# Graph attention with layer norm on 8 cores: new entity pieces, a later gate on the adjacency loads, and a tail split between VectorE and GpSimd

**Profiler page.** The page is one execution under the profiler, slowest core; times in us unless marked ns, Lnnn a source line. Parts: engine busy times, 40 slices in busy tenths (PEclk is TensorE's granted clock), DMA queues, the critical chain, the costliest instruction groups (busy, mean ns, idle before and its releaser), DMA issues.

```text
span 70.1 us, 889 instructions; the slowest of 8 cores (69.0 to 70.4 us)
## 1 busy us (share of the span) xinstructions
PE 55.8 (80%) x218; PEld 20.9 (30%) x218; DVE 51.2 (73%) x119; ACT 45.5 (65%) x121; POOL 30.9 (44%) x37
## 2 busy tenths in 40 slices
PE   3750696799998999999998899999999999960000
PEld 1040220315352344333332343253333334430000
DVE  3040369794079996999999987999999749169850
ACT  0700382083495998999868969458979999950120
POOL 5099600000000007991997980089689995100000
PEclk9999999999999999999999999999999999999955
DMA  0799999999999999999600000000000000000002
GB/s 0 128 191 173 198 197 150 175 175 168 169 178 151 159 154 161 159 178 180 119 16 0 0 0 0 0 0 0 0 5 0 0 0 0 0 0 0 0 0 75
DMA packets 2180, 5.71 MB, mean 81 GB/s; under 512 B 320, under 2 KB 704, under 8 KB 2176
## 3 DMA queue, kind: packets, MB, share of 16 engines
q0 software_dynamic: 1152, 4.19, 37.4%
q1 hardware_dynamic: 800, 1.21, 7.9%
q10 hardware_dynamic: 224, 0.26, 2.3%
HBM read 9.73 MB, written 0.13 MB: 141 GB/s over the span
## 4 chain that ended last, share of the span: by engine, by line
DVE 40%; ACT 18%; issue 14%; PE 12%; DMA 11%; SPq 2%; DVEq 0%; ACTq 0%
DVE z L478 12%; DMA ent<-ent_rows 11%; ACT prob L636 9%; DVE wall L343 4%; DVE m_wall L383 4%; PE numer L798 3%; ACT scaled L592 3%; DVE m_row L362 3%; PE absent L735 3%; PE turned L685 2%; DVE ent_wa L329 2%; DVE s L335 2%; ACT thermo L558 2%; ACT prob L613 2%; PE numer L780 2%
## 5 line engine op out<-in xcount | busy, mean ns | idle before, releaser
L305 POOL TENSOR_TENSOR m_wall<-m_row,wall 128x512 bf16<-128x512 bf16 x20 | 24.3, 1241 | 25.4 <-DVE m_row L362 18.6
L780 PE MATMUL numer<-prob,ent 128*65 128x512 f32 x54 | 25.8, 599 | 0.4 <-ACT prob L636 0.4
L636 ACT ACTIVATE prob<-z,s_bias 128x512 f32<-128x512 f32 x27 | 18.9, 719 | 3.5 <-DVE z L478 3.5
L478 DVE SCALAR_TENSOR_TENSOR z<-s1p,s_kink,m_wall 128x512 f32<-128x512 f32 x27 | 19.1, 741 | 0.8 <-POOL m_wall L305 0.5
L558 ACT ACTIVATE thermo<-steps_row,s_next 128x128 bf16<-128x128 bf16 x30 | 10.1, 394 | 1.9 <-DVE s_next L423 1.9
L780 PEld LDWEIGHTS numer<-prob,ent 128*65 128x65 f32 x54 | 6.6, 137 | 10.9 <-ACT prob L636 6.4
L735 PE MATMUL absent<-wall,thermo 128*128 128x512 bf16 x32 | 8.9, 410 | 0.1
L685 PE MATMUL turned<-ent,ones 128*128 128x512 f32 x8 | 5.8, 842 | 3.0 <-DMA ent<-ent_rows 3.0
L329 DVE TENSOR_TENSOR ent_wa<-ent,aux 128x640 f32<-128x640 f32 (+2 forms) x4 | 2.7, 686 | 6.1 <-DMA ent<-ent_rows 3.5
L343 DVE TENSOR_SCALAR wall<-adj 128x2048 bf16<-128x2048 bf16 x8 | 6.8, 875 | 0.4 <-DMA adj<-adj_t 0.4
L555 ACT ACTIVATE ent_row<-ent_wa 128x64 f32<-128x64 f32 x10 | 2.4, 245 | 5.0 <-DVE ent_wa L329 5.0
(11 more groups left out here) (107 smaller groups left out, 60.2 us busy)
## 6 DMA issues: line engine op xcount, KB each, us to landing
adj<-adj_t POOLq DMA_DIRECT2D x8, 512.0 KB, 19.6
ent<-ent_rows SPq DMA_DIRECT2D x2, 325.0 KB, 7.6
ent<-ent_rows SPq DMA_DIRECT2D x1, 260.0 KB, 6.1
ent<-ent_rows ACTq DMA_DIRECT2D x1, 130.0 KB, 2.6
xt<-x_t ACTq DMA_DIRECT2D x1, 128.0 KB, 5.4
xr<-x_rows SPq DMA_DIRECT2D x1, 128.0 KB, 8.7
out<-y_out SPq DMA_DIRECT2D x1, 128.0 KB, 1.7
wa<-w_a SPq DMA_DIRECT2D x1, 16.5 KB, 2.8
```

The lines of the kernel that those rows point to most:

```text
L305: nc.gpsimd.tensor_tensor(m_wall[:, t % YR, :], m_row[:, g % 2, :], tile_of(wall, t), ALU.add).then_inc(m_wall_by_pool, 1)
L478: nc.vector.scalar_tensor_tensor(out=z[:, t % ZR, :], in0=s1p[:, :], scalar=s2_kink[:, t:t + 1], in1=m_wall[:, t % YR, :], op0=ALU.max, op ...
L636: nc.scalar.activation(prob[:, t, :], z[:, t % ZR, :], ACT.Exp, bias=s2_bias[:, t:t + 1]).then_inc(prob_made, 1)
L780: mm = nc.tensor.matmul(numer[g % 2][0:FE, :], ent[:, t, :], prob[:, t, :], start=t == START[g], stop=t == START[g + 1] - 1, skip_group_ch ...
```

**Starting point.**

- median of 3 executions: 72.27 us (72.26 to 72.49)
- profiled execution, its own time: 72.55 us
- its span, slowest core: 70.4 us (cores 69.0 to 70.4)
- PE busy: 55.8 us, 80% of the span
- DVE busy: 51.2 us, 73%
- ACT busy: 45.5 us, 65%
- POOL busy: 30.9 us, 44%
- adjacency loads: 4.19 MB in a queue of 37.4% of the 16 DMA engines' span
- entity, item and weight loads: 1.21 MB and 0.26 MB, 7.9% and 2.3%
- chain that ended last: DVE 40%, ACT 18%, issue 14%, PE 12%, DMA 11%

**Task.**

```python
# x (4096, 64), adj (4096, 4096) of 0 and 1, entity_embs (4096, 64), W (64, 64), a (128, 1)
Wh = item_embs @ W
We = entity_embs @ W
scores = (Wh @ a[:64, 0])[:, None] + (We @ a[64:, 0])[None, :]
e = jnp.where(scores > 0, scores, 0.2 * scores)
e = jnp.where(adj > 0, e, -9e15)
attention = jax.nn.softmax(e, axis=1)
h = jax.nn.elu(attention @ entity_embs + item_embs)
out = layernorm(x + h)          # x is item_embs; over the last axis, eps 1e-5
```

**Change tried.**

- The entity rows come in five pieces of 4, 4, 8, 10 and 6 tiles in place of 4, 8, 10, 10; other tiles' scores are added up by ScalarE (9 in place of 10). `x_t` is loaded behind the entity pieces on the SP queue.
- The adjacency loads are issued behind the landing of the fourth piece, not the first; `x_rows` is loaded after all adjacency loads have landed, not after the first.
- TensorE does two of the four entity sums and two filler matmuls ahead of the spread of the maximum (before: one entity sum, then `s1p`); `s1p` is computed behind the level rows of the first group. VectorE waits for it ahead of the first `z`, not ahead of the first maximum.
- The last five tiles go in halves (before: four). The last rescaling of the sums and the copies of the first two halves out of PSUM move from ScalarE to VectorE, behind its last `z`. The reciprocal root is found for each half; GpSimd centres and scales the first half of the output, VectorE the second; each half is stored by itself.
- Nearly all slots are set anew.

```diff
@@ -20,42 +20,42 @@
...
 LOADS = (4, 4, 4, 4, 4, 4, 4, 4)
-PIECES = (4, 8, 10, 10)
-ROWS_BY_ACT = (4, 5, 6, 7, 8, 9, 10, 11, 30, 31)
+PIECES = (4, 4, 8, 10, 6)
+ROWS_BY_ACT = (12, 13, 14, 15, 21, 22, 23, 24, 25)
 QUAD = 4
-BY_DVE = (4, 0, 1, 1, 4, 0, 2, 0)
-WALL_AT = (-1, -1, 3, 3, 6, 9, 9, 12)
-COUNT_AT = (-1, -1, 3, 3, 6, 9, 10, 12)
-REACH_AT_PE = (-2, -1, 3, 12)
-REACH_AT_DVE = (-2, 0, 4, 13)
+BY_DVE = (4, 0, 0, 1, 3, 0, 1, 3)
+WALL_AT = (-1, -1, 2, 3, 6, 9, 10, 12)
+COUNT_AT = (-1, 0, 3, 3, 6, 9, 11, 12)
+REACH_AT_PE = (-2, 0, 3, 12)
+REACH_AT_DVE = (-2, 0, 4, 14)
 REACHED_BEFORE = (-2, 1, 4, 13)
...
 LEV_AT = (-2, 2, 5, 13)
-MAX_AT = (0, 3, 7, 16)
-QUAD_AT = (0, 4, 8, 10, 16, 17, 22, 26)
+MAX_AT = (0, 3, 6, 16)
+QUAD_AT = (0, 3, 8, 10, 16, 19, 21, 24)
 LEVELS_BY_DVE = (0, 1)
...
 BEFORE_LOOP = 4
-LEVELS_SLOT = (0, 1, 1, 1, 2, 2, 2, 3, 4, 4, 5, 6, 7, 7, 8, 8, 9, 9, 10, 10)
-COLS_AT = (-2, 3, 7, 16)
-RESCALE_AFTER = (-2, 3, 10, 18)
-COPY_AFTER = (6, 8, 25)
-TURN_AT = (8, 17, 27)
-TAKE_AT = (16, 19, 31)
-ENT_AT = (-2, 0, 0)
+LEVELS_SLOT = (0, 1, 1, 1, 1, 2, 2, 4, 5, 5, 7, 7, 8, 8, 8, 9, 9, 10, 10, 10)
+COLS_AT = (-2, 3, 6, 22)
+RESCALE_AFTER = (-2, 3, 8, 31)
+COPY_AFTER = (5, 9, 18)
+TURN_AT = (7, 16, 23)
+TAKE_AT = (10, 18, 27)
+ENT_AT = (-2, 1)
 ENT_SUM_AT = 4
-BARE_AT = 21
+BARE_AT = 26
 UNIFORM_AFTER = 31
-SCALE_AFTER = (2, 26, 30)
-X_LESS_AT = 19
-APART = 4
-COPY_END_AT = (2, 3)
-TURN_END_AT = (3, 3)
-EXP_FIRST = False
+SCALE_AFTER = (19, 23, 11)
+X_LESS_AT = 26
+APART = 5
+TURN_END_AT = (2, 2)
+EXP_FIRST = True
 WARM = 4
+FILL = 2
 
@@ -276,11 +280,14 @@
...
                 sp.dma_start(ent[:, PIECE[n], :], ent_rows[:, PIECE[n], :]).then_inc(ent_loaded[n], 16)
-            sp.wait_ge(adj_loaded[0], 16)
+            sp.dma_start(xt[:, :], x_t).then_inc(xt_loaded, 16)
+            sp.wait_ge(adj_loaded[NL - 1], 16)
             sp.dma_start(xr[:, :, :], x_rows).then_inc(xr_loaded, 16)
+            sp.wait_ge(y_out_by_pool, 1)
+            sp.dma_start(out[:, 0:CH // 2, :], y_out[:, 0:CH // 2, :]).then_inc(out_stored, 16)
             sp.wait_ge(y_out_made, 1)
-            sp.dma_start(out, y_out[:, :, :]).then_inc(out_stored, 16)
-            sp.wait_ge(out_stored, 16)
+            sp.dma_start(out[:, CH // 2:CH, :], y_out[:, CH // 2:CH, :]).then_inc(out_stored, 16)
+            sp.wait_ge(out_stored, 32)
 
@@ -290,7 +297,7 @@
...
                            allow_small_or_imprecise_dtypes=True).then_inc(steps_made, 1)
-            pool.wait_ge(ent_loaded[0], 16)
+            pool.wait_ge(ent_loaded[3], 16)
             for v in range(NL):
@@ -310,9 +317,16 @@
...
                                             ALU.mult).then_inc(uniform_made, 1)
-            pool.wait_ge(scaled_made, (G - 2) * CH)
+            pool.wait_ge(last_scaled, 1)
             pool.wait_ge(uniform_made, 1)
             nc.gpsimd.tensor_tensor(scaled[:, :, :], scaled[:, :, :], uniform[:, :, :], ALU.add).then_inc(uniform_added, 1)
+            pool.wait_ge(moments_made, CH // 2)
+            nc.gpsimd.tensor_tensor(centered[:, 0:CH // 2, :], y[:, 0:CH // 2, :],
+                                    moments[:, 0:CH // 2, 0:1].to_broadcast([P, CH // 2, F]), ALU.subtract).then_inc(centered_by_pool, 1)
+            pool.wait_ge(centered_by_pool, 1)
+            pool.wait_ge(rstd_made, 1)
+            nc.gpsimd.tensor_tensor(y_out[:, 0:CH // 2, :], centered[:, 0:CH // 2, :],
+                                    rstd[:, 0:CH // 2].unsqueeze(2).to_broadcast([P, CH // 2, F]), ALU.mult).then_inc(y_out_by_pool, 1)
 
@@ -330,7 +344,7 @@
...
             def add_up(n):
-                dve.wait_ge(ent_wa_made, n + 1 if n else 1)
+                dve.wait_ge(ent_wa_made, n + 1)
                 part = slice(PIECE_AT[n], next(t for t in range(PIECE_AT[n], TILES + 1) if t == PIECE_AT[n + 1] or t in ROWS_BY_ACT))
@@ -366,6 +380,7 @@
...
                 nc.vector.tensor_tensor(m_wall[:, 0, part], m_row[:, 0, part], wall[:, part], ALU.add).then_inc(m_wall_made, 1)
+                dve.wait_ge(s1p_mm, 1)
                 dve.wait_ge(m_wall_made, n + 1)
@@ -380,6 +395,8 @@
...
                 dve.wait_ge(walls_made, LOAD_OF[at + n - 1] + 1)
+                if at + n > YR:
+                    dve.wait_ge(z_made, done(at + n - 1 - YR))
                 nc.vector.tensor_tensor(m_wall[:, at % YR:at % YR + n, :], m_row[:, g % 2, :].unsqueeze(1).to_broadcast([P, n, N_I]),
@@ -400,13 +417,10 @@
...
             dve.wait_ge(row_mm, 1)
-            multiply(0)
-            add_up(0)
-            multiply(1)
-            for n in range(2, NP):
+            for n in range(NP):
                 multiply(n)
                 add_up(n)
-            dve.wait_ge(s2_made, NP - 1)
+            dve.wait_ge(s2_made, NP)
             dve.wait_ge(s2_by_act, len(ROWS_BY_ACT))
@@ -438,7 +452,6 @@
...
             dve.wait_ge(s2_kink_made, 1)
-            dve.wait_ge(s1p_mm, 1)
             for n in range(2):
@@ -488,6 +501,15 @@
...
 
+            dve.wait_ge(acc_made, G - 1)
+            dve.wait_ge(rescale_made, G - 1)
+            nc.vector.tensor_tensor(scaled[:, :, :], acc[:, :, :], rescale[:, G - 1, :].unsqueeze(2).to_broadcast([P, CH, FE]),
+                                    ALU.mult).then_inc(last_scaled, 1)
+            dve.wait_ge(sums_turned, G - 1)
+            for n in range(2):
+                dve.wait_ge(last_sums, 1)
+                nc.vector.tensor_copy(numer_sb[:, HALVES[n]], numer[(G - 1) % 2][0:FE, HALVES[n]]).then_inc(last_copied, 1)
+
             def halves_of(n):
@@ -525,8 +547,6 @@
...
                 dve.wait_ge(moments_made, (n + 1) * CH // 2)
-                nc.vector.tensor_tensor(centered[:, part, :], y[:, part, :], moments[:, part, 0:1].to_broadcast([P, CH // 2, F]),
-                                        ALU.subtract).then_inc(centered_made, 1)
 
@@ -538,15 +558,17 @@
...
             find_moments(1)
-            dve.wait_ge(centered_made, 2)
-            dve.wait_ge(rstd_made, 1)
-            nc.vector.tensor_tensor(y_out[:, :, :], centered[:, :, :], rstd[:, :].unsqueeze(2).to_broadcast([P, CH, F]),
+            part = halves_of(1)
+            nc.vector.tensor_tensor(centered[:, part, :], y[:, part, :], moments[:, part, 0:1].to_broadcast([P, CH // 2, F]),
+                                    ALU.subtract).then_inc(centered_made, 1)
+            dve.wait_ge(centered_made, 1)
+            dve.wait_ge(rstd_made, 2)
+            nc.vector.tensor_tensor(y_out[:, part, :], centered[:, part, :], rstd[:, part].unsqueeze(2).to_broadcast([P, CH // 2, F]),
                                     ALU.mult).then_inc(y_out_made, 1)
...
             act.dma_start(ent[:, PIECE[0], :], ent_rows[:, PIECE[0], :]).then_inc(ent_loaded[0], 16)
-            act.dma_start(xt[:, :], x_t).then_inc(xt_loaded, 16)
             nc.scalar.preload_act_table_set("natural_log_exp_and_others")
@@ -611,12 +633,6 @@
...
                 nc.scalar.activation(prob[:, t, part], z[:, t % ZR, part], ACT.Exp, bias=s2_bias[:, t:t + 1]).then_inc(prob_made, 1)
-
-            def copy_end(n):
-                part = HALVES[n]
-                act.wait_ge(last_sums, 1)
-                act.wait_ge(sums_turned, G - 1)
-                nc.scalar.copy(numer_sb[:, part], numer[(G - 1) % 2][0:FE, part]).then_inc(last_copied, 1)
 
@@ -642,17 +658,13 @@
...
                         copy_sums(g - 1)
-                    if g >= 2 and t == SCALE_AFTER[g - 1]:
+                    if 2 <= g < G - 1 and t == SCALE_AFTER[g - 1]:
                         scale_sums(g)
...
                         lay_levels(LEVELS_BY_ACT[EARLY_BY_ACT + BEFORE_LOOP + n])
-            for at in range(APART + 1):
-                for n in range(2):
-                    if COPY_END_AT[n] == at:
-                        copy_end(n)
-                if at < APART:
-                    make_end_prob(1, TILES - APART + at)
+            for t in range(TILES - APART, TILES):
+                make_end_prob(1, t)
 
@@ -662,15 +674,21 @@
...
             act.wait_ge(last_sums, 2)
-            nc.scalar.copy(numer_end[:, :], numer[G % 2][0:FE, HALVES[1]]).then_inc(last_copied, 1)
+            nc.scalar.copy(numer_end[:, :], numer[G % 2][0:FE, HALVES[1]]).then_inc(end_copied, 1)
             if not EXP_FIRST:
                 exp_half(0)
+
+            def root(n):
+                part = slice(n * CH // 2, (n + 1) * CH // 2)
+                act.wait_ge(moments_made, (n + 1) * CH // 2)
+                nc.scalar.activation(log_var[:, part].unsqueeze(2), moments[:, part, 1:2], ACT.Ln, bias=eps[:, :]).then_inc(log_var_made, 1)
+                act.wait_ge(log_var_made, n + 1)
+                nc.scalar.activation(rstd[:, part], log_var[:, part], ACT.Exp, scale=-0.5).then_inc(rstd_made, 1)
+
+            act.wait_ge(consts_made, 5)
+            root(0)
             exp_half(1)
-            act.wait_ge(consts_made, 5)
-            act.wait_ge(moments_made, CH)
```

(25 more changed lines are left out.)

**Effect.** Slower: a run takes 2.0% more time than it did.

The changed kernel takes 73.88 us in the median (73.44 to 75.28, 4 runs) against 72.27 us: slower by a ratio of 1.0197 (95% interval 1.0137 to 1.0256), where 69.8 us had been forecast. Medians here are over all executions, while every ratio compares only those in the faster of the two states in which the cores of a die can run, so a ratio is not the quotient of the medians beside it. Its profiled execution took 74.05 us, with a span of 72.3 us on the slowest core.

The account below looks back on a forecast made before the run. The start was taken as bound by a chain from entity pieces through scores, spread, levels and first wall to counts, the tail by serial VectorE work. Sum: -1.8 - 0.9 + 0.4 + 0.6 - 0.8 = -2.5 us, so 69.8 us (68.3 to 71.5).

Parts of the forecast that it names:

- The next limit: Start: with the entities through earlier, the first adjacency load, issued later, becomes the limit, landing near 12.4 us.
- the entity scores would be done 2.5 us earlier: Start: with the gate on the fourth piece, the entities should be through about 2.5 us earlier.
- the first term of the sum: Start: the four counts begin 1.8 us earlier, entered as -1.8 us.
- The 12.4 us for the landing: Start: estimated time at which the first adjacency load lands, behind the gate on the fourth entity piece.
- the DMA engines to be full all along: Adjacency loads: they end no earlier, since DMA was full all along; no size of its own.
- Counts at full clock: Start: TensorE, busier earlier, runs the four counts faster than their first 1.89 us (1.02 us later); -0.9 us.
- The cost of s1p behind the level rows: Between level rows and first z: s1p now stands there, about 0.4 us exposed at the fast speed; +0.4 us.
- The 0.6 us for walls that come too late: Adjacency loads end no earlier and VectorE had already waited 1.09 us for the second; +0.6 us.
- The tail: End, a serial VectorE chain: less ScalarE rescaling and a halved last multiply, against added VectorE work; net -0.8 us.
- The strongest way to a slower time: First adjacency load at 15 us or later, s1p slow, new slots stalling TensorE, no tail gain; about 73 us.
- The chance of 0.07 for slower: Whole kernel: chance given to a slower time, beside 0.89 for faster and 0.04 for within 0.3%.

**Why the prediction was wrong.**

The main cause of the slower time is the gate that holds the adjacency loads back until the fourth of the five entity pieces has landed. With that one wait moved back to the first piece, the otherwise unchanged new kernel took 0.981 of the time of before (0.969 to 0.993) instead of 1.020; on the third piece it took 0.999; and the gate with the new pieces, put into the old kernel by themselves, cost 3.7% (2.9 to 4.5%). The gate brought the entity scores forward by 0.7 us and put the first wall back by 2.5 us, taking the latest core of either profile (the maximum of the scores at 11.40 against 12.10 us, the first wall at 16.75 against 14.23 us).

1. The next limit was named rightly and its time was not. The prediction said that the entity scores would be done 2.5 us earlier and that the first adjacency load, landing near 12.4 us, would become the limit; the counts would start 1.8 us earlier. The scores were done 1.3 us earlier on the slowest core (11.40 against 12.72 us for the start of the maximum), so that step was too large as well. But the first wall started between 13.08 and 16.75 us by core, against 13.27 to 14.83 us before, and the counts between 13.83 and 17.50 us, against 14.01 to 15.57 us. This is the step that failed, the first term of the sum: forecast at -1.8 us, it was a loss of 1.7 us from the slowest core of one profile to the slowest core of the other (17.27 against 15.57 us).

2. The 12.4 us for the landing was an estimate for which the prediction named no row, and no core of the changed kernel reached it: the earliest first wall started at 13.08 us, on core 2. On core 6 the landing is made up of three parts: the loads were issued at 9.25 us, their first packet moved 2.8 us later, and the wall was started another 4.4 us later, at 16.52 us. The prediction took the DMA engines to be full all along. That was true before: the first adjacency packet moved at 6.7 to 8.0 us, with no gap behind the entity packets. With the gate, the engines stood idle for 0.9 to 3.0 us before the first adjacency packet, which moved at 9.5 to 12.3 us. The gap is only a part of the cause: with the gate on the third piece it was gone on six of eight cores, and five cores still waited 1.06 to 2.17 us for the first load. That the adjacency then simply comes behind more of the entity rows is the likely reason; what the gap alone costs was not measured.

3. The prediction put down the first load's landing as one number for all cores, while the time is that of the slowest. In each of the pairs 0 and 1, 2 and 3, 6 and 7, one core issued its loads 0.7 to 1.2 us ahead of the other and built its first wall 2.6 to 3.7 us ahead of it (core 2: 8.02 and 13.08 us; core 3: 9.25 and 16.75 us); cores 4 and 5, which issued within 0.17 us of each other, both got theirs in the middle, at 15.84 and 15.87 us. The Trainium skill, "HBM Reference", section "Specifications (TRN2)", says that two cores share the bandwidth of one memory domain. The rows can fit that: from the first adjacency packet to the wall it took 5.4 to 5.5 us on cores 4 and 5, which started together, and 3.6 to 4.0 us on the cores that were ahead of their neighbours. But most of the distance within a pair was there before that packet (core 2 had it at 9.5 us, core 3 at 12.3 us), and no run isolated the sharing. Three cores ended at 66.8 to 67.9 us, better than any core before (69.0 us at the least), and the slowest at 72.3 us.

4. Counts at full clock, forecast at -0.9 us, did not come. The four counts took 1.89 us on every one of the eight cores, as before. This second missed term would have been missed without the late wall too: with the gate put back to the first piece, the load was in time and the counts took 1.84 to 1.89 us all the same. The extra early work on TensorE went with a higher clock on five cores (the first matmuls for top took 1.12 us there, against 2.07 us on all cores before), but it did not last until the counts. On core 6 the engine had been idle for 1.75 us for the maximum of the scores, ran top in 1.12 us, and the granted clock fell to 0.50, which is the 1.2 GHz level, at about 13.1 us, 3.4 us ahead of the wall; it was back at 1.00 only at 26.8 us (with the gate put back it was back by 20.2 us on every core), and s1p took 2.07 us. On core 1 s1p took 1.70 us, on the six others 1.12 to 1.21 us. The Trainium skill, "TensorE: Matmul & The Clock Gate", section "Loop structure matters more than you think", says that a long wait for DMA between matmuls makes TensorE fall to its lower clock; here the clock fell before that wait, and it fell on all eight cores too where the load was in time, so this fall is not shown to come from the wait for DMA. With twelve filler matmuls in the gap, the counts took 1.03 to 1.11 us and the kernel 1.011 of the time of before instead of 1.020. So a gain was to be had from the clock, of about 0.9% with the fillers' own delay in it, but the change as it stands did not get it.

5. The cost of s1p behind the level rows was forecast at 0.4 us. On the slowest core the first z waited 1.01 us for it, as s1p ran at the lower clock and took 2.07 us; with the gate put back it waited 0.60 us, s1p taking 1.66 us. The size was low and the mechanism right. The 0.6 us for walls that come too late in the steady part were too much, although the adjacency stream ended at up to 40.0 us instead of 36.6 us: from the first z to the copy of the last sums the slowest core took 42.06 us against 41.84 us.

6. The tail, forecast at -0.8 us, gave -1.30 us, from the copy of the last sums to the end of the span. The first half is taken up earlier against the last sums, so that the last addition comes 0.91 us after that copy and not 2.10 us, which is 1.19 us of the gain; the last multiply and both stores are halves. Which of the tail's edits does it was not tried one by one. With the gate put back this gain is most of what is left: the first z comes at 20.72 us there on the slowest core, as before (20.78 us), the tail is again 1.3 us shorter, and the kernel is 1.9% faster.

7. The strongest way to a slower time that the prediction gave, a first load at 15 us or later with s1p at the lower clock and about 73 us, is in part what happened: the first wall started at 15.8 us or later on five cores, and s1p ran at the lower clock on two of them. But the steady part lost only 0.2 us, and the tail did gain. The chance of 0.07 for slower was far too low for a term that rested on one estimate of a landing time which no row showed.

What stays open: why the first adjacency packet moved 2.7 to 3.1 us after the issue on cores 1, 3 and 6 and 1.4 to 1.5 us after it on the five others; and what lets the clock fall just ahead of the counts. That the new entity pieces alone are harmless was not run by itself; with the gate on the first piece the new kernel, which has them, is faster.

**What to carry to other kernels.**

Before holding back one load so that another lands sooner, price both: what the favoured one gains, and when the first byte of the held one moves and its consumer starts. Here the earliest of three gates was the best, also against one that left the DMA engines almost without a gap. A gate behind the landing of the last but one transfer can also leave the engines idle for the whole time from issue to first byte: read the DMA row for a hole. Before pricing an earlier finish on one chain, look at the next thing that its consumer waits for, core by core, since the slowest of eight decides. Work moved ahead on TensorE to raise its clock is worth nothing if the clock is down again when the work that should profit starts: look at the duration of that work.

**What the runs showed of the hardware.**

- The delay from the issue of GpSimd's load to its first packet was not constant: 1.4 to 1.5 us on five cores and 2.7 to 3.1 us on three of one execution, with DMA engines that were idle for most of it. In the kernel before, where the entity rows kept the engines busy, it was 3.0 to 4.3 us. The Trainium skill, "DMA: Bandwidth & Descriptors", section "Specifications", gives a first-byte latency of about 1 us for loads issued by GpSimd; the five cores lie somewhat above it, the three far above, and the measurement decides.
- In the start the granted-clock row can read 1.00 while matmuls run at the lower pace: in the kernel before, four counts took 1.89 us at 1.00 and later 1.02 us at the same 1.00. The row showed the later falls, to 0.50, but no rise ahead of them. In the start, the duration of a matmul says which level it is, and the row does not.
- A difference of about a microsecond in the issue between two neighbouring cores went with a larger one in the start of the wall: 0.73 us (core 6 behind core 7) with 2.6 us, 1.23 us (core 3 behind core 2) with 3.7 us.
